# First experts' rows brought back by indirect gathers, and the second attention's setup, queries and row maxima laid beside them

## The edit

The result tiles go to `z_rows` in slot order by plain DMAs of SP, and GpSimd brings each row tile's two results back by an indirect gather (32 in all) once the last tile is stored. The arithmetic for scatter targets goes, and `target` is each row's slot. The two blocks become one, so that each engine goes from the first experts' program to the second attention's without the boundary. The layer norm, picking, turning and splitting are steps of the one list, chunk by chunk. The queries are made in halves: of tiles 0 to 7 (four groups of four heads, 128 columns) after chunk 1, and of tiles 8 to 15 between units 2 to 14. The maxima of the first four turns, 24 in all, stand beside chunks 2 and 3, ahead of the first unit; none stands beside units 0 to 13. The units have two score banks up to unit 17, then three; `p_lo` has three buffers instead of four, the denominator and its reciprocal one instead of two. The second experts' weights are loaded in two parts, one after the last result tile is stored and one after the last chunk is added.

```diff
+        def sync(sp):
...
+            for n in range(TILES0):
+                sp.wait_ge(s_out, n + 1)
+                sp.dma_start(z_rows[n * P:(n + 1) * P, :], out[:, n % NOB, :]).then_inc(s_out_dma[n % NOB], 16)
-                back = z_rows[0:PAD_ROW, :].rearrange("(k t p) e -> p k t e", p=P, k=K0)
-                for c in range(NC):
-                    for k in range(K0):
-                        sp.dma_start(rows[:, k, c * TB:(c + 1) * TB, :], back[:, k, c * TB:(c + 1) * TB, :]).then_inc(s_rows[c], 16)
...
-                for n in range(TILES0):
-                    if n + NG < TILES0:
-                        gather(n + NG)
-                    pool.wait_ge(s_out, n + 1)
-                    nc.gpsimd.indirect_dma_start(out=z_rows[:, :], out_offset=bass.IndirectOffsetOnAxis(ap=target[:, n:n + 1], axis=0),
-                                                 in_=out[:, n % NOB, :], in_offset=None).then_inc(s_out_dma[n % NOB], 16)
+            for n in range(NG, TILES0):
+                gather(n)
...
+            done(nc.vector.tensor_copy(slot_i[:, :], slot[:, :]))
+            nc.vector.tensor_copy(target[:, :], slot[:, :]).then_inc(s_found, 1)
...
+    def over(self, engine):
+        engine.wait_ge(self.s_out, TILES0)
+        self.stored(engine)
...
+                before.gpsimd(pool)
+                def back(t, k):
+                    nc.gpsimd.indirect_dma_start(out=rows[:, k, t, :], out_offset=None, in_=handed.z_rows[:, :],
+                                                 in_offset=bass.IndirectOffsetOnAxis(ap=handed.target[:, k * T + t:k * T + t + 1], axis=0)
+                                                 ).then_inc(s_back[t // TB], 16)
+                handed.over(pool)
+                for t in range(T):
+                    for k in range(K0):
+                        back(t, k)
...
+                before.sync(sp)
+                handed.over(sp)
+                later.load_units(sp, 1)
+                sp.wait_ge(s_fused, 2 * T)
+                later.sync(sp)
+                later.load_units(sp, 0)
...
+ROWS_BEFORE = 4
+QK_AT = {2: 4, 6: 5, 10: 6, 14: 7}
+OWN_AT, WIDE_AT = 16, 18
+    steps = [(what, c) for c in range(2) for what in ("fuse", "root", "centre", "pick", "turn", "norm")]
+    steps += [("qk", 0), ("fuse", 2), ("qk", 1), ("root", 2), ("qk", 2), ("centre", 2), ("qk", 3)]
+    for step, share in ((("pick", 2), 3), (("turn", 2), 3), (("norm", 2), 5), (("fuse", 3), 4), (("root", 3), 3), (("centre", 3), 4), (("pick", 3), 2), (("turn", 3), 2),
+                        (("norm", 3), CHUNKS1 * T)):
+        steps.append(step)
+        until = min(given + share, needed[ROWS_BEFORE - 1])
+        steps += maxima[given:until]
...
+        if u in QK_AT:
+            steps.append(("qk", QK_AT[u]))
+        if u < max(QK_AT):
+            pace = 0
...
-        NPB, NLOW, NRAW = 5, 4, 2
+        NPB, NLOW, NRAW = 5, 3, 2
+        score_bank = lambda u: SCORE_BANK + (u % 2 if u < WIDE_AT else (u - WIDE_AT) % 3)
...
+                    if what == "fuse":
+                        dve.wait_ge(s_back[n], 16 * K0 * TB)
+                        for t in range(n * TB, (n + 1) * TB):
+                            nc.vector.scalar_tensor_tensor(out=chip.y[:, t, :], in0=rows[:, 0, t, :], scalar=gates[:, t, 0:1], in1=chip.x[:, t, :],
+                                                           op0=ALU.mult, op1=ALU.add).then_inc(s_fused, 1)
...
```

More of the change, by code:

```diff
@@ L7 @@
 from contextlib import ExitStack
+from dataclasses import dataclass
 import concourse.bass as bass
@@ L158 @@
 PIECES0 = 4
+NOB0 = 4
 HOT = 9
+EARLY0, POOLED0 = T // 2, 2
+NORMED0 = T - EARLY0 - POOLED0
 GATES_AT = 3
 WK_AT = (9, 11, 13, 15)
-SOURCE, OWNER, TARGET = 1, 2, 3
-ROW_DMAS0 = 16 * K0
-PAD_ROW, PAD_ROWS = K0 * S, 4
+SOURCE, OWNER = 2, 3
+ROW_DMAS0 = 16 * K0 * TB
 ROUTE_SLOT = 0
@@ L866, in product, with __init__, stored, layer0_experts @@
     return nc.tensor.matmul(out, w_lo, x_hi, start=False, stop=stop, **kw)
-def layer0_experts(chip, experts, weights):
+@dataclass
+class Programs:
+    sync: object
+    gpsimd: object
+    tensor: object
+    scalar: object
+    vector: object
+class Handed:
+    def __init__(self, chip, experts, ctx):
+        sb = lambda name, shape, dt=F32: ctx.enter_context(chip.nc.sbuf_tensor("f0_" + name, shape, dt, side="right"))
+        self.n_bias, self.gates, self.target = sb("n_bias", [P, T]), sb("gates", [P, T, K0]), sb("target", [P, PAIRS0], U32)
+        sem = lambda name: chip.sem("f0_" + name)
+        self.rows = experts.rows
+        self.z_rows = chip.nc.dram_tensor("z_rows", (TILES0 * P, E), F32, kind="Internal").ap()
+        self.s_out, self.s_out_dma = sem("out"), [sem(f"kept{b}") for b in range(NOB0)]
+        self.s_std, self.s_rstd, self.s_x = sem("std"), sem("rstd"), sem("x")
+    def stored(self, engine):
+        for b in range(NOB0):
+            engine.wait_ge(self.s_out_dma[b], 16 * len(range(b, TILES0, NOB0)))
+    def over(self, engine):
+        engine.wait_ge(self.s_out, TILES0)
+        self.stored(engine)
+def layer0_experts(chip, experts, weights, handed):
     nc, io, ps = chip.nc, chip.io, chip.ps
@@ L875, in layer0_experts @@
         sb("held", [P, experts.held // 4])
-        NG, NXB, NOB = 6, 3, 4
-        w1_hi, w1_lo, w2, marks, rows = experts.w1_hi, experts.w1_lo, experts.w2, experts.marks, experts.rows
+        n_bias, gates, target = handed.n_bias, handed.gates, handed.target
+        NG, NXB, NOB = 6, 3, NOB0
+        w1_hi, w1_lo, w2, marks = experts.w1_hi, experts.w1_lo, experts.w2, experts.marks
         route, b_raw, router_w = experts.route, experts.bias, experts.router
@@ new lines, in gpsimd, with gather @@
+        def gpsimd(pool):
+            nc.gpsimd.memset(zeros[:, :], 0.0).then_inc(s_const, 1)
+            nc.gpsimd.memset(run[:, 0, :], 0.0).then_inc(s_const, 1)
+            pool.wait_ge(s_rstd, 1)
+            for t in range(T - POOLED, T):
+                norm_rows(chip, nc.gpsimd, t).then_inc(s_x_pool, 1)
+            def gather(n):
+                if n >= NG:
+                    pool.wait_ge(s_in_ps, n - NG + 1)
+                nc.gpsimd.indirect_dma_start(out=x_in[:, n % NG, :], out_offset=None, in_=x_rows[:, :],
+                                             in_offset=bass.IndirectOffsetOnAxis(ap=source[:, n:n + 1], axis=0)).then_inc(s_in[n % NG], 16)
+            pool.wait_ge(s_stored, 32)
+            pool.wait_ge(s_found, SOURCE)
+            for n in range(NG):
+                gather(n)
+            for n in range(NG, TILES0):
+                gather(n)
@@ L1353, in last_unit @@
     return UNIT_OF[turn, (ORDER1[turn] + 1) * CHUNK_TILES - 1]
+ROWS_BEFORE = 4
+QK_AT = {2: 4, 6: 5, 10: 6, 14: 7}
+OWN_AT, WIDE_AT = 16, 18
+VALUES_AT = 19
 def layer1_steps():
-    steps = []
-    first_unit = [UNIT_OF[turn, 0] for turn in range(CHUNKS1)]
     maxima = []
@@ L1363, in layer1_steps @@
     needed = [maxima.index(("peak", turn)) + 1 for turn in range(CHUNKS1)]
-    given = needed[0]
-    steps += maxima[:given] + [("shift", 0)]
-    shifts, divided = 1, 0
+    first_unit = [UNIT_OF[turn, 0] for turn in range(CHUNKS1)]
+    steps = [(what, c) for c in range(2) for what in ("fuse", "root", "centre", "pick", "turn", "norm")]
+    steps += [("qk", 0), ("fuse", 2), ("qk", 1), ("root", 2), ("qk", 2), ("centre", 2), ("qk", 3)]
+    given, shifts, divided = 0, 0, 0
+    for step, share in ((("pick", 2), 3), (("turn", 2), 3), (("norm", 2), 5), (("fuse", 3), 4), (("root", 3), 3), (("centre", 3), 4), (("pick", 3), 2), (("turn", 3), 2),
[3 more added lines that the diff above has]
+        steps += maxima[given:until]
+        given = until
+        while ("peak", shifts) in steps and steps[-1] != ("peak", shifts):
+            steps.append(("shift", shifts))
+            shifts += 1
     for u, (turn, kt) in enumerate(UNITS1):
+        while shifts <= turn:
+            steps.append(("shift", shifts))
+            shifts += 1
         steps.append(("scores", u))
@@ L1375, in layer1_steps @@
             divided += 1
-        soon = range(turn + 1, min(turn + SHIFTS1, CHUNKS1))
-        if not dividing or turn + 1 < CHUNKS1 and first_unit[turn + 1] - u <= MARGIN1 + 1:
-            pace = max([0] + [-(-(needed[n] - given) // max(first_unit[n] - MARGIN1 - u, 1)) for n in soon])
+        if u in QK_AT:
+            steps.append(("qk", QK_AT[u]))
+        if u == OWN_AT:
+            steps.append(("own", 0))
+        if u < max(QK_AT):
+            pace = 0
+        elif not dividing or turn + 1 < CHUNKS1 and first_unit[turn + 1] - u <= MARGIN1 + 1:
+            pace = max([0] + [-(-(needed[n] - given) // max(first_unit[n] - MARGIN1 - u, 1)) for n in range(turn + 1, CHUNKS1)])
         else:
@@ L1472, in sync, with load_units @@
     def sync(self, sp):
-        io = self.chip.io
-        sp.dma_start(self.router[:, :], io["router1"]).then_inc(self.s_router, 16)
-        for n in range(self.LOADS):
```

(108 more changed lines are left out.)

866 lines of the change are left out of this document (413 added, 453 removed).

## The program it belongs to

```python
x = L0_attn_x                                   # (1, 2048, 128)
x = _layernorm(x + _L0_attn_ref(x, ...))        # 16 heads of 8, a band of 128 to either side
x = _layernorm(x + _L0_ffn_ref(x, ...))         # 8 experts, hidden 512, the top 2 of each row
x = _layernorm(x + _L1_attn_ref(x, ...))        # causal, 16 heads of 64
x = _layernorm(x + _L1_ffn_ref(x, ...))         # 32 experts, hidden 96, the top 4, and a shared one

def _L0_ffn_ref(x, w_router, w1, b1, w2, b2):
    probs = softmax(xf @ w_router); topk_w, topk_idx = top_k(probs, 2)
    h = gelu(einsum('te,ieh->tih', xf, w1) + b1)
    out = einsum('tih,ihe->tie', h, w2) + b2
    return sum(out * weights[..., None], axis=1)

def _L1_attn_ref(x, wq, wk, wv, wo):
    scores = where(causal, einsum('bhqd,bhkd->bhqk', q, k) * scale, -inf)
    return einsum('bse,he->bsh', einsum('bhqk,bhkd->bhqd', softmax(scores), v), wo)
```

## Baseline

| | before |
|---|---|
| median of 3 runs | 738.04 us (734.55 to 741.98) |
| profiled execution | 733.5 us, span 731.3 us (slowest core, core 3) |
| PE busy | 594.5 us, 81% |
| DVE busy | 433.3 us, 59% |
| ACT busy | 381.9 us, 52% |
| POOL busy | 287.6 us, 39% |
| granted TensorE clock, mean | 0.904 on core 3; 0.902 and 0.854 on the dies |
| result tiles scattered by GpSimd | 39, 38.6 us busy |
| row tiles gathered by GpSimd | 39, 38.7 us busy |
| second experts' weight load, 2 DMAs of 3,328 KB | 22.0 us to landing (median) |
| first and last exponential of the units | 522.5 us and 664.3 us |

### One profiled run, no edit

The page is one execution under the profiler, slowest core; times in us unless marked ns, Lnnn a source line. Parts: engine busy times, 40 slices in busy tenths (PEclk is TensorE's granted clock), DMA queues, the critical chain, the costliest instruction groups (busy, mean ns, idle before and its releaser), DMA issues. The chain is left out here.

```text
span 731.3 us, 11189 instructions; the slowest of 8 cores (722.9 to 731.3 us)
## 1 busy us (share of the span) xinstructions
PE 594.5 (81%) x3488; PEld 432.0 (59%) x3488; DVE 433.3 (59%) x1288; ACT 381.9 (52%) x831; POOL 287.6 (39%) x325
## 2 busy tenths in 40 slices
PE   4695999999999987615987888926689899999796
PEld 1463656656566654514876776815456676677585
DVE  5069766966889963586453343466678764522334
ACT  2644478657856568572433343337334455574642
POOL 6000222322334348204564555400144576684351
PEclk9869899999999999756999899955798999999898
DMA  3202000200020340321111112142900000000000
GB/s 100 57 2 57 1 1 1 60 1 2 1 58 2 112 145 1 103 72 26 37 45 34 37 40 36 35 115 67 336 1 1 1 0 1 0 1 2 0 1 8
DMA packets 20075, 29.23 MB, mean 40 GB/s; under 512 B 2386, under 2 KB 14164, under 8 KB 19252
## 3 DMA queue, kind: packets, MB, share of 16 engines
q1 hardware_dynamic: 17524, 23.41, 11.2%
q0 software_dynamic: 2496, 5.12, 2.8%
HBM read 20.59 MB, written 3.74 MB: 33 GB/s over the span
## 5 line engine op out<-in xcount | busy, mean ns | idle before, releaser
L659 DVE CUSTOM_DVE_ANT_0 ps<-ps,const 128x384 f32<-128x384 f32 (+1 forms) x256 | 133.7, 565 | 32.0 <-PE ps L500 31.2
L608 ACT ACTIVATE a_probs<-ps 128x384 f32<-128x384 f32 (+1 forms) x256 | 110.2, 484 | 67.3 <-PE ps L518 66.4
L1570 POOL TENSOR_TENSOR a_p_lo<-a_probs,a_p_hi 128x512 fp32r<-128x512 f32 x72 | 88.7, 1236 | 73.0 <-ACT a_probs L1712 71.7
L518 PE MATMUL ps<-a_q_st,a_k_own 128*128 128x384 f32 (+1 forms) x256 | 93.2, 385 | 5.1 <-DVE a_row_max L659 5.0
L500 PE MATMUL ps<-a_k_own,a_q_st 128*128 128x384 f32 (+1 forms) x256 | 88.6, 368 | 9.7 <-DMA a_k_own<-a_k_st 4.9
L439 POOL TENSOR_SCALAR_AFFINE_SELECT a_probs<-a_probs 128x512 f32<-128x512 f32 x60 | 40.1, 669 | 128.1 <-ACT a_probs L608 128.1
L1711 ACT ACTIVATE a_p_hi<-ps 128x512 fp32r<-128x512 f32 x72 | 41.4, 574 | 75.4 <-PE ps L866 51.2
L518 PEld LDWEIGHTS ps<-a_q_st,a_k_own 128*128 128x128 f32 x256 | 47.6, 191 | 38.5 <-ACT a_probs L608 25.8
L443 POOL TENSOR_SCALAR_AFFINE_SELECT a_probs<-a_probs 128x512 f32<-128x512 f32 x60 | 38.7, 644 | 70.2 <-ACT a_probs L608 70.2
L1748 DVE TENSOR_REDUCE a_row_max<-ps 128x1 f32<-128x512 f32 (+3 forms) x80 | 47.9, 607 | 28.8 <-PE ps L1610 17.4
L500 PEld LDWEIGHTS ps<-a_k_own,a_q_st 128*128 128x128 f32 x256 | 48.8, 195 | 23.5 <-ACT a_vT L578 7.6
(11 more groups left out here) (307 smaller groups left out, 1375.7 us busy)
## 6 DMA issues: line engine op xcount, KB each, us to landing
f_w<-in_ffn SPq DMA_DIRECT2D x2, 3328.0 KB, 22.0
a_k_own<-a_k_st SPq DMA_DIRECT2D x16, 256.0 KB, 4.3
f_raw<-in_w SPq DMA_DIRECT2D x2, 2048.0 KB, 12.5
f_rows<-z_rows SPq DMA_DIRECT2D x8, 256.0 KB, 5.7
x<-in_x SPq DMA_DIRECT2D x4, 256.0 KB, 6.4
x_rows<-x SPq DMA_DIRECT2D x2, 512.0 KB, 3.9
f_x_in<-x_rows,f_source POOLq DMA_INDIRECT x39
z_rows<-f_out,f_target POOLq DMA_INDIRECT x39
```

The costliest lines, as they stand in the source:

```text
L518: nc.tensor.matmul(ps[:, score_bank(u), (lo - kb + 1) * P:(hi_t - kb + 2) * P], k_own[:, b, a, kb * P:(kb + 1) * P], q_st[:, g % QB0, lo * ...
L608: nc.scalar.activation(probs[:, (g * T + kb) % PB0, a, cols], ps[:, score_bank(u), cols], ACT.Exp, scale=SCALE0).then_inc(s_exp, 1)
L659: nc.vector.tensor_tensor_reduce(out=sc, in0=sc, in1=chip.const[:, CONST_MASK + (lo - t + 1) * P:CONST_MASK + (hi_t - t + 2) * P], scale=1 ...
L1570: nc.gpsimd.tensor_tensor(p_lo[:, u % NLOW, lo:], probs[:, u % NRAW, lo:], p_hi[:, u % NPB, lo:].bitcast(F32), ALU.subtract).then_inc(s_p_ ...
```

## On the chip

The edit cost 1.7% of the run time.

Over four runs the changed kernel took 747.51 to 775.84 us, median 759.69, against a median of 736.29 us for the kernel before on the same chip. In two of the four one die ran at a lower clock, and the comparison leaves these out: the other two took 747.51 and 750.79 us, and the ratio to the kernel before is 1.0174, with a 95% interval of 1.0126 to 1.0222. That is slower by 1.7%, about 749 us, where 742 was forecast.

What follows compares the result with a forecast made beforehand. TensorE was taken to bound the units' stretch, busy for 133 of 144 us. 9 us lost before the first exponential, less 3 in the units and 2 in the loop, gave 4 us more: 742 us, range 729 to 753.

Steps and rivals of the forecast that it cites:

- the loop's term: Experts' loop: relief of GpSimd and the shorter routing give perhaps 2 us.
- the gap's: Last result tile to second attention's first exponential: last chunk held back, first exponential at about 531, 9 us later.
- GpSimd was waiting for results, not holding them: Experts' loop: GpSimd waits for results, so its relief and the shorter routing save only perhaps 2 us.
- 32 gathers at 1.22 us, 39 us in all: After the last tile's store: gathers start 1.22 us apart, 32 take about 39 us, chunks land near 487 to 516.
- the forecast's strongest way to a slower time: First gathers: the 3.3 MB weight load beside them could slow all chunks, first unit at 541 us, end at 752.
- Chunks 0 and 1 keep step with the gathers, chunks 2 and 3 are held back: Gap: chunks 2 and 3 share VectorE and ScalarE with four query groups and 24 maxima; last chunk added at 521.
- Twenty maxima fewer make the units 3 us shorter: Second attention's units: maxima and peaks save about 5 and 2 us, 48 narrow query products cost about 4; 3 gained.
- the 7 forecast: Units: twenty maxima with their masks save about 5 us, three peaks with waits 2 us.
- the 4 us forecast: Units: 48 narrow query products come in for about 4 us.

## Afterwards

### Why the time lay in the predicted range though its terms were far off

The forecast was 742 us, no change within 1%, from 9 us lost in the gap between the first experts' last tile and the second attention's first exponential, 3 gained in the units and 2 in the experts' loop. Measured were 747.51 and 750.79 us in the two runs that are compared, slower by 1.7%. They lie inside the stated range of 729 to 753 us; the median of all four, 759.69, does not. No change within 1% had been called the likeliest, with 0.45, and slower by more than that had 0.35. That the time lay in the range is luck: on the cores that set the time the loop's term was wrong by 29 us and the gap's by 34, and they nearly cancelled. Below, the loop is the time from the first of the 39 result tiles to the last, the gap that from there to the first exponential of the second attention, a chunk is four row tiles of the rows brought back, and the undisturbed cores are those of the die without the late updates told of next.

**The main cause.** Plain stores in place of the scatters took 31 us from the loop of the slowest core, and the gap took 43 back. On every core the gap grew by some 25 us, about 10 for a later first chunk and 15 in the chain behind it; with that alone the kernel would have stayed level, as cores 0 to 3 did. What made the kernel slower came beside the 32 indirect gathers, one every 1.21 us on all eight cores: semaphore updates that arrived up to 10 us late on one die. Cores 4 to 7 took 88 to 94 us for the gap, cores 0 to 3 only 74 to 76; the latter's spans were 727 to 732 us, level with the 723 to 731 of the kernel before, and cores 4 to 7 set the time with 738 to 746. With every second gather left out, no die was behind (72 to 75 us on all cores) and the kernel took 734.2 us. With plain DMAs in place of the gathers, which leave the rows unsorted, it took 725.1.

**"GpSimd was waiting for results, not holding them", so 2 us in the loop.** This step failed most, by an order of size. GpSimd did wait, 48.4 us for results on core 3. But its scatters were what made the other engines wait: with them replaced by plain stores, and nothing else changed but that the rows come back unsorted, the loop fell from 101 to 126 us to 95 to 97 on all cores and the kernel from 737 to 711 us. The clue stood in the waits of the loop before: ScalarE waiting up to 4.9 us for a product of TensorE, and 20.0 us in six waits put down to "remote". That an engine is idle does not show that its DMAs cost the others nothing.

**32 gathers at 1.22 us, 39 us in all.** Right: 1.21 us, and 37.8 us from the first start to the last. The first chunk came 17 to 19 us after the last result, 15 being forecast; with the 3.3 MB weight load moved behind the last chunk it came after 13.6 to 13.9, and the kernel still took 746.4 us. The load does delay the chunks, as the forecast's strongest way to a slower time said, but by 4 us and not by 10; late updates, which it did not name, did the rest.

**Chunks 0 and 1 keep step with the gathers, chunks 2 and 3 are held back.** Undisturbed, the second chunk is added 10.0 us after the first, near the 9.5 forecast, the third 12.3 later and the last 18.6 after that. But it is not the gathers that set this pace: with plain DMAs, which bring all rows within 7 us, the distances are the same (10.0, 12.2 and 18.6). The gathers set when the first chunk comes; from there the chain of adding, norming, picking, turning, queries and maxima holds all later chunks. The chain is the term that was mis-sized: from the first chunk to the first exponential the forecast had 44 us (487 to 531), and it took 57, against 42 before. So the gap, which was to grow by 9 us, grew by 25 even on the undisturbed die. Of the chain's 15 us the 20 early maxima are about 10: with them back between the units an undisturbed gap was 64 to 67 us.

**Twenty maxima fewer make the units 3 us shorter.** The units stayed at 140 to 147 us. The maxima are worth 10 us or more there (units of 152 to 160 us with them back), more than the 7 forecast, but the units took in more than the 4 us forecast. Units 0 to 11 did become shorter, 24 to 29 us against 33 to 35; units 12 to 19 gave it back, with 25 to 27 us against 17 to 19. No maxima stand beside units 0 to 13, and 16 bunch into units 14 to 19, where 8 stood before. On core 7 TensorE waits between the exponentials of units 16 and 17 for a maximum that VectorE takes up only after a reciprocal of 3.36 us; before, no maximum stood beside units 15 and 16, where that reciprocal runs:

```profile
572.93 3.36 DVE L1859 RECIPROCAL a_rec<-ps 128x512 f32<-128x512 f32 x1 [1.32 <-PE ps L1713]
...
577.67 0.50 PE L1665 MATMUL ps<-a_x_hi,a_qk_hi 128*128 128x512 f32 x1 [2.60 <-DVE a_row_max L1835]
```

The granted clock was 0.61 from 577.6 to 582.0 us, behind this wait, and 0.67 from 567.9 to 573.0, behind one of 1.5 us in unit 14. How much of the 8 us is the bunching, how much the waits and how much the clock was not tried apart. The queries had their share: matmuls of half the columns start as far apart as whole ones, 0.21 us at half clock and 0.11 to 0.12 at full, so that halving them doubled their number for nothing, and leaving out two thirds of them made the kernel 5 to 6 us faster. A third score bank from the first unit on gained nothing, and the smaller buffers did not hold TensorE: in the units it never waits for GpSimd's low part, and for the denominators 2.6 to 4.1 us in all, against 3.0 before.

**Other causes ruled out.** Loading of instructions is not what held ScalarE on core 7 from 469.8 to 480 us, in the longest late wait, before a copy that needs TensorE's transposes alone. The DMA view of core 7 from 470 to 500 us lists one queue, GpSimd's, and no packet of an instruction queue:

```profile
q0 software_dynamic: 448, 0.92, 11.6%
```

The Trainium skill, "Runtime: NRT & Kernel Launch", section "Instruction fetch mechanics", says that a sequencer fetches its next page by a DMA queue of its own while it runs the current one; the trace, with no such packet in the wait, agrees that none was being fetched. Nor is it the number of DMAs alone: the loop of the changed kernel has a gather and a store per tile, as many DMAs as the gather and scatter before, and no late updates. The Trainium skill, "DMA: Bandwidth & Descriptors", section "Why a DMA increments its semaphore by 16 and not by 1", says that each engine which takes part in a DMA, up to 16 of them, posts its own increment of the semaphore, for either kind of issue. No run here shows increments one by one.

**What stays open.** What in the indirect DMAs delays the updates, whether it is how many they are or how dense, why one die alone, and which: cores 0 to 3 in the kernel before, with the weight load moved and with the early maxima put back between the units, cores 4 to 7 in the changed kernel. The disturbed cores also have fewer semaphore records in the trace (4,890 to 4,973 a core against 5,724 to 5,764 in the changed kernel). With every second gather left out one die lacks some too (5,061 to 5,132 against 5,501 to 5,525), though none of its updates made a wait; whether taking the profile has a part in the late updates was not tried.

Of the 14 us by which the reorganised attention was dearer than the old one (725 us with plain DMAs bringing the rows back, against 711 with the plain stores alone), all lie in the gap (63 to 66 us against 49 to 51). Putting the early maxima back only moved some 10 us of it into the units, two thirds of the query matmuls, more than the halving added, are worth 5 to 6 us, and the score banks none. The clock may have a share: the granted clock was 0.50 from 448 to 516 us on core 0 of the changed kernel, nearly all of its gap, where before on core 3 it was 0.50 from 478 to 508 us, then 1.00 for 7 us, in which a part of the queries ran, and 0.50 again. That was not tried apart either.

### What to carry to other kernels

Before moving an indirect DMA, look at what the other engines wait for while it runs: waits whose producer had long ended, "remote" ones, and cores of one die that take longer over the same stage were its price here, and replacing a scatter by plain stores was worth 26 us. Such a gain is kept only if the return does not pay in the same coin: half as many gathers, half as densely, left no die behind, and which of the two it takes is not known. A product split into halves of 128 columns should be costed by the distance of its starts, not by its columns. The waits of units 16 and 17 speak against bunching maxima where VectorE divides, though moving them away from there was not tried.

### What the runs showed of the hardware

- With indirect DMAs issued every 1.21 us by all eight cores, semaphore updates between engines of one core came up to 10 us late on one die (end of the transposes 469.79, update recorded 479.94). With half as many, one every 1.98 us, no wait showed a late one.
- One gather per tile beside a plain store, about every 2.6 us, left the loop at 95 to 97 us on all cores; one gather and one scatter per tile took 101 to 126.
- Eight plain DMAs of 256 KB brought 2 MB back in 6.92 us; 32 gathers of 64 KB took 37.8 us from the first start to the last.
- Matmuls of 128 and of 256 columns, each with a new weight of 128 by 128, started 0.21 to 0.22 us apart while the granted clock was 0.50, TensorE having had little to do before, and 0.11 to 0.12 us apart where it was 1.00.
